# Attention and quantized feed-forward: three banks for the maxima, one for the value products, two buffers for the weights' share, and new places

### Which function is being tuned?

```python
def attn(q, k, v, Wq, bq, Wk, bk, Wv, bv, Wo, bo):
    proj = lambda x, W, b: (x @ W.T + b).reshape(B, -1, 16, 32).transpose(0, 2, 1, 3)
    qh, kh, vh = proj(q, Wq, bq), proj(k, Wk, bk), proj(v, Wv, bv)
    scores = jnp.einsum('bhqd,bhkd->bhqk', qh, kh) / math.sqrt(32)
    out = jnp.einsum('bhqk,bhkd->bhqd', jax.nn.softmax(scores, axis=-1), vh)
    return out.transpose(0, 2, 1, 3).reshape(B, -1, 512) @ Wo.T + bo

def fp4(x):                      # blocks of 16 along the last axis
    scale = jnp.maximum(jnp.max(jnp.abs(xb), axis=-1, keepdims=True) / 6.0, 1e-12)
    return GRID[jnp.searchsorted(MID, jnp.abs(xb / scale))] * jnp.sign(xb) * scale

x = x + attn(layernorm(x), ctx, ctx, Wq, bq, Wk, bk, Wv, bv, Wo, bo)
h = layernorm(x)
h = silu(fp4(h) @ fp4(w_gate).T) * (fp4(h) @ fp4(w_up).T)
x = x + fp4(h) @ fp4(w_down).T
```

### What does the change do?

The value products use one bank for all groups instead of two in turn, and each group's first value product waits for the heads of the group just before it. The bank that this frees becomes a third one for maxima. The weights' share has two buffers with a pair of semaphores each: a share is loaded in the slot before the one that quantizes it and stored in the slot after it. stack_low waits for the low part of the keys as well. The places of almost all units in all four slots are new. Of the places of the second to fourth slot only some are shown here.

```diff
@@ -58,104 +58,100 @@
 
 PLACES = (
     {
-        "max": (0.05, 0.05, 0.76, 1.84, 1.97, 2.64, 3.51, 4.2, 4.67, 5.64, 7.38, 7.6, 8.09, 8.77),
-        "shift": 10.23,
-        "pv": (10.48, 10.52, 13.95),
-        "inverse": (4.23, 5.82),
-        "heads": 6.15,
-        "heads_hi": 6.12,
-        "sum_lo": 10.01,
-        "k": (4.22, 6.36),
-        "k_lo": (5.22, 7.8),
-        "q": 8.0,
-        "q_lo": 8.45,
-        "v": (0.62, 9.28, 10.32),
-        "out": (0.89, 7.58),
-        "ctx": (1.32, 1.32, 4.66, 5.25),
-        "xt": (0.05, 2.49),
-        "xt_lo": (0.05, 2.97),
-        "norm": (8.5, 10.21),
-        "norm2": (8.68, 11.9),
+        "max": (0.33, 0.37, 0.51, 1.8, 1.99, 2.05, 4.01, 4.64, 4.69, 6.6, 6.7, 7.57, 8.2, 8.79),
+        "shift": 9.92,
+        "pv": (11.15, 13.92, 13.92),
+        "inverse": (1.59, 2.47),
+        "heads": 3.47,
+        "heads_hi": 6.91,
+        "sum_lo": 8.05,
+        "k": (3.01, 5.26),
+        "k_lo": (5.47, 7.13),
+        "q": 7.96,
+        "q_lo": 8.16,
+        "v": (1.16, 9.3, 9.64),
+        "out": (0.05, 10.75),
+        "ctx": (0.05, 6.03, 6.92, 11.12),
+        "xt": (0.05, 0.05),
+        "xt_lo": (0.1, 5.76),
+        "norm": (0.05, 1.32),
+        "norm2": (0.65, 1.88),
         "load": 2.6,
         "load_res": 6.6,
         "add_bias": 11.9,
-        "ffn_quant": (5.59, 7.15, 7.79, 8.77, 10.97, 11.67, 11.85, 11.9, 11.9, 11.9, 11.9),
-        "ffn_store": 11.6,
+        "ffn_quant": (4.81, 4.84, 6.4, 6.97, 8.82, 9.44, 9.81, 10.38, 10.99, 11.9, 11.9),
...
-        "max": (0.05, 0.4, 0.41, 0.64, 1.31, 2.76, 3.89, 4.52, 5.6, 7.36, 8.31, 8.56, 9.34, 9.49),
...
-        "pv": (11.71, 12.38, 12.38),
-        "inverse": (2.11, 2.46),
-        "heads": 3.34,
...
-        "k": (0.5, 3.3),
-        "k_lo": (1.11, 4.62),
...
-        "out": (0.39, 5.5),
-        "ctx": (0.05, 0.05, 3.66, 5.37),
...
+        "max": (0.05, 0.05, 0.15, 0.74, 1.36, 2.86, 3.79, 3.99, 5.73, 7.15, 8.21, 8.55, 9.04, 9.28),
...
+        "pv": (11.75, 12.84, 12.84),
+        "inverse": (2.39, 3.15),
+        "heads": 5.32,
...
+        "k": (0.05, 3.03),
+        "k_lo": (1.34, 4.97),
...
+        "out": (0.38, 5.68),
+        "ctx": (0.07, 0.07, 0.99, 5.0),
...
-        "max": (0.05, 0.05, 0.75, 1.75, 3.77, 3.78, 4.74, 5.19, 6.61, 7.73, 9.03, 9.34, 9.98, 10.36),
...
-        "pv": (11.5, 11.5, 12.21),
-        "inverse": (5.33, 8.85),
-        "heads": 10.37,
...
-        "k": (3.92, 7.74),
-        "k_lo": (6.4, 9.57),
...
-        "out": (5.43, 7.41),
-        "ctx": (0.05, 0.05, 0.05, 0.07),
...
+        "max": (0.05, 0.05, 1.01, 1.7, 2.25, 4.04, 4.69, 5.36, 6.56, 7.03, 7.68, 9.5, 9.51, 10.31),
...
+        "pv": (11.3, 11.68, 12.21),
+        "inverse": (5.64, 7.58),
+        "heads": 9.13,
...
+        "k": (5.16, 7.43),
+        "k_lo": (5.53, 9.19),
...
+        "out": (11.12, 11.66),
+        "ctx": (0.05, 0.53, 0.64, 0.65),
...
-        "max": (0.05, 0.05, 0.39, 0.42, 0.83, 1.47, 3.64, 4.54, 6.32, 6.92, 7.11, 7.35, 8.46, 8.8),
...
-        "pv": (8.45, 11.97, 12.66),
-        "inverse": (0.05, 0.48),
-        "heads": 1.65,
...
-        "k": (0.64, 6.92),
-        "k_lo": (3.14, 10.11),
...
-        "out": (1.84, 6.3),
-        "ctx": (0.05, 0.05, 0.05, 0.05),
...
+        "max": (0.05, 0.05, 0.05, 0.32, 0.37, 0.4, 3.62, 5.56, 6.03, 6.65, 6.9, 7.08, 8.38, 8.78),
...
+        "pv": (8.66, 12.75, 12.89),
+        "inverse": (0.26, 0.35),
+        "heads": 0.61,
...
+        "k": (1.19, 6.66),
+        "k_lo": (1.54, 7.33),
...
+        "out": (0.55, 2.42),
+        "ctx": (0.61, 0.61, 1.07, 3.43),
...
@@ -195,9 +191,12 @@
         add(at["sum_lo"], ("sum_lo", g - 1))
     if g in FFN_SLOTS:
         m = FFN_SLOTS.index(g)
-        add(0.11, ("ffn_load", m))
         add(at["ffn_quant"], *[("ffn_quant", m, n + 1) for n in range(QSTEPS)])
-        add(at["ffn_store"], ("ffn_store", m))
+    for m, slot in enumerate(FFN_SLOTS):
+        if g == (slot + 1) % NG and not (first and g == 0):
+            add(0.2, ("ffn_store", m if slot + 1 < NG else m - 3))
+        if g == (slot - 1) % NG and not (last and slot == 0):
+            add(0.3, ("ffn_load", m if slot else m + 3))
     if g == 1 and not first:
         add(at["out"], ("out", -1, 0), ("out", -1, 1))
     if g == 0 and not last:
@@ -230,7 +229,7 @@
 def start_units():
 
     units = [("load_x", 0), ("load_w", 0), ("load_ctx", 0), ("load_w", 1), ("load_w", 2), ("load_w", 3)]
-    units += [("norm", 0, 0), ("norm", 0, 1), ("norm2", 0, 0), ("norm2", 0, 1)]
+    units += [("ffn_load", 0), ("norm", 0, 0), ("norm", 0, 1), ("norm2", 0, 0), ("norm2", 0, 1)]
     units += [("split_w", 0)] + [("ctx", 0, c) for c in range(KC)] + [("split_w", 1), ("need_w", 0)]
     units += [("k", 0, 0), ("xt", 0, 0), ("k_lo", 0, 0), ("xt_lo", 0, 0), ("xt", 0, 1), ("k", 0, 1)]
     units += [("xt_lo", 0, 1), ("need_w", 1), ("k_lo", 0, 1), ("q", 0), ("mask_q", 0), ("q_lo", 0)]
@@ -244,7 +243,7 @@
 
 
 END_UNITS = [unit for place, unit in sorted(attend_units(NG - 1), key=lambda item: item[0]) if place >= 12]
-END_UNITS += [("inverse", 3, 0), ("inverse", 3, 1), ("heads", 3), ("heads_hi", 3), ("sum_lo", 3), ("out", 0, 0), ("out", 0, 1)]
+END_UNITS += [("ffn_store", 2), ("inverse", 3, 0), ("inverse", 3, 1), ("heads", 3), ("heads_hi", 3), ("sum_lo", 3), ("out", 0, 0), ("out", 0, 1)]
 
 
 def attention(nc, ctx, dram, ident, ln_consts, x1, ffn_raw, ffn_quant, batches):
@@ -292,7 +291,8 @@
     xt_part = [sb(f"xt_part{h}", [P, KC, SQ], F32R) for h in range(2)]
     res = sb("res", [QH, 2, D])
     share = F * D // (P * batches)
-    fw_share, fw_power = sb("fw_share", [P, share]), sb("fw_power", [P, share])
+    fw_share = [sb(f"fw_share{i}", [P, share]) for i in range(2)]
+    fw_power = sb("fw_power", [P, share])
     fw_scales = [sb(f"fw_{n}", [P, share // BLK]) for n in ("amax", "scale", "inv_scale")]
     stats = sb("stats", [QH, 2, 6])
     mean_var = sb("mean_var", [QH, 2, 2])
@@ -305,9 +305,9 @@
     shift_rows = [q[:, :, :].rearrange("p h q -> p (h q)").rearrange("p (m c) -> p m c", c=P) for q in qstack]
 
     score_bank = [bank(f"score_bank{i}") for i in range(2)]
-    max_bank = [bank(f"max_bank{i}") for i in range(2)]
+    max_bank = [bank(f"max_bank{i}") for i in range(3)]
     proj_bank = [bank(f"proj_bank{i}") for i in range(2)]
-    pv_bank = [bank(f"pv_bank{i}") for i in range(2)]
+    pv_bank = bank("pv_bank")
 
 
     names = ("score", "max", "shift", "k", "q", "v", "xt", "out", "pv")
@@ -336,7 +336,7 @@
     neg_zeroed = sem("neg_max_zeroed")
     head_mask_made = sem("head_mask_made")
     masked = sem("q_masked")
-    fw_loaded = sem("fw_share_loaded")
+    fw_loaded = [sem(f"fw_share_loaded{i}") for i in range(2)]
     small_loaded = sem("small_loaded")
     w_loaded = [sem(f"w_loaded{n}") for n in range(4)]
     w_hi_done = sem("w_hi_done")
@@ -346,7 +346,7 @@
     pads_zeroed = sem("pads_zeroed")
     ones_stacked = sem("ones_stacked")
     fw_steps = sem("fw_quant_steps")
-    fw_stored = sem("fw_share_stored")
+    fw_stored = [sem(f"fw_share_stored{i}") for i in range(2)]
     STACK_DMAS = 5 * HG
 
     def index_of(unit, b):
@@ -380,15 +380,15 @@
 
     def phases(engine, body):
 
-        body(0, start_units(), [None, None], [None, None])
+        body(0, start_units(), [None, None], [None] * 3)
         v_end = [("v", 0, 0, KT - 2), ("v", 0, 0, KT - 1)]
-        m_end = [("max", 0, 2 * MT - 1), ("shift", 0, 0)]
-        body(0, batch_units(True, False), list(v_end), m_end[::-1])
+        m_end = [("max", 0, 2 * MT - 2), ("max", 0, 2 * MT - 1), ("shift", 0, 0)]
+        body(0, batch_units(True, False), list(v_end), list(m_end))
         for b in range(1, batches - 1):
             body(b, batch_units(False, False), list(v_end), list(m_end))
         v_last = [("v", 0, 1, KT - 2), ("v", 0, 1, KT - 1)]
         body(batches - 1, batch_units(False, True), list(v_end), list(m_end))
-        body(batches - 1, END_UNITS, v_last, [None, None])
+        body(batches - 1, END_UNITS, v_last, [None] * 3)
 
     block = ctx.enter_context(nc.Block())
 
@@ -405,10 +405,10 @@
                     proj_last[proj % 2] = u
                     proj += 1
                 if kind in ("max", "shift"):
-                    out = max_bank[mx % 2]
-                    if max_last[mx % 2] is not None:
-                        freed(pe, max_last[mx % 2], b)
-                    max_last[mx % 2] = u
+                    out = max_bank[mx % 3]
+                    if max_last[mx % 3] is not None:
+                        freed(pe, max_last[mx % 3], b)
+                    max_last[mx % 3] = u
                     mx += 1
                 if kind == "k":
                     lo, hi = KSPLIT[u[2]], KSPLIT[u[2] + 1]
@@ -488,20 +488,20 @@
                     p = u[2]
                     reached(pe, exp_done, count(b, "score", t, p, HG - 1))
                     if p == 0:
-                        reached(pe, normalized, count(b, "sum", t - 2))
```

(150 more changed lines are left out.)

### What does the profiler show before the change?

The page is one execution under the profiler, slowest core; times in us unless marked ns, Lnnn a source line. Parts: engine busy times, 40 slices in busy tenths (PEclk is TensorE's granted clock), DMA queues, the critical chain, the costliest instruction groups (busy, mean ns, idle before and its releaser), DMA issues. The chain is left out here.

```text
span 2309.4 us, 44227 instructions
## 1 busy us (share of the span) xinstructions
PE 2176.8 (94%) x17252; PEld 1858.0 (80%) x17252; DVE 1803.6 (78%) x2979; ACT 756.7 (33%) x1549; POOL 198.8 (9%) x226
## 2 busy tenths in 40 slices
PE   5999999999999999999999999975999999999998
PEld 4888788788888888888888888844788888888886
DVE  4777777677767777777777777746999999999986
ACT  4434344344433443434334434332111111111111
POOL 1011111111101101111011011100000000000000
PEclk9999999999999999999999999987999999999999
DMA  5343434434344344343443443333000100100000
GB/s 160 102 117 89 117 90 116 123 89 122 93 112 122 88 121 109 98 120 94 118 125 88 125 117 91 91 120 111 20 28 32 36 27 32 36 27 32 32 19 28
DMA packets 124010, 197.22 MB, mean 85 GB/s; under 512 B 29776, under 2 KB 72272, under 8 KB 121280
## 3 DMA queue, kind: packets, MB, share of 16 engines
q1 hardware_dynamic: 123840, 194.86, 30.7%
HBM read 75.67 MB, written 23.33 MB: 43 GB/s over the span
## 5 line engine op out<-in xcount | busy, mean ns | idle before, releaser
L604 DVE TENSOR_REDUCE row_max<-max_bank 128x1 f32<-128x376 f32 (+1 forms) x896 | 455.8, 540 | 207.9 <-PE max_bank L469 203.3
L534 ACT ACTIVATE probs<-score_bank 125x448 f32<-125x448 f32 x768 | 391.1, 543 | 272.8 <-PE score_bank L483 268.0
L469 PE MATMUL max_bank<-k_high,q_masked 128*128 128x376 f32 (+1 forms) x896 | 287.4, 360 | 47.5 <-DVE row_max L604 44.8
L483 PE MATMUL score_bank<-qstack,kstack 103*128 103x224 f32 x1536 | 292.9, 283 | 8.2 <-DMA qstack<-q_part 5.1
L483 PEld LDWEIGHTS score_bank<-qstack,kstack 103*128 103x128 f32 x1536 | 254.4, 191 | 42.4 <-issue 30.2
L1103 PE MATMUL gate_bank<-ffn_gate_hi,f_xqt 128*128 128x512 f32 (+1 forms) x672 | 219.1, 387 | 8.1 <-DVE f_xqt L1209 8.1
L469 PEld LDWEIGHTS max_bank<-k_high,q_masked 128*128 128x128 f32 x896 | 155.8, 192 | 88.2 <-DVE row_max L604 65.7
L443 PE MATMUL proj_bank<-wv_hi,ctx_hi 128*128 128x256 f32 x768 | 218.6, 285 | 4.3 <-DVE wo_lo L692 4.3
L498 PE MATMUL pv_bank<-probs,values 125*32 125x224 f32 x3072 | 221.4, 360 | 0.0
L504 PE MATMUL pv_bank<-probs,ones 125*32 125x224 f32 x3072 | 217.4, 355 | 0.0
L443 PE MATMUL proj_bank<-wv_hi,ctx_lo 128*128 128x256 f32 x768 | 217.1, 283 | 0.0
(11 more groups left out here) (121 smaller groups left out, 4153.4 us busy)
## 6 DMA issues: line engine op xcount, KB each, us to landing
kstack<-k_high SPq DMA_DIRECT2D x512, 93.8 KB, 2.2
ctx_raw<-in_ctx SPq DMA_DIRECT2D x16, 1500.0 KB, 7.4
kstack<-k_low SPq DMA_DIRECT2D x256, 93.8 KB, 2.2
qstack<-q_part SPq DMA_DIRECT2D x768, 28.0 KB, 1.9
ffn_quant<-fw_share SPq DMA_DIRECT2D x48, 176.0 KB, 2.0
fw_raw<-ffn_quant SPq DMA_DIRECT2D x33, 256.0 KB, 4.1
xn<-in_x SPq DMA_DIRECT2D x16, 448.0 KB, 9.3
res<-in_x SPq DMA_DIRECT2D x16, 448.0 KB, 3.8
```

The source lines that it names most:

```text
L469: nc.tensor.matmul(out[:, 0:hi - lo], masked_columns[t % 2][:, m * P:(m + 1) * P], k_part[t % 2][0][:, lo:hi], start=True, stop=True).then ...
L483: last = nc.tensor.matmul(score_bank[j % 2][:, k * SQ:(k + 1) * SQ], kstack[t % 2][0:STK, j, kt * KW:kt * KW + P], qstack[t % 2][:, j, :], ...
L534: nc.scalar.activation(probs[p][:, j, :, :], score_bank[j % 2][0:KW, 0:2 * SQ].rearrange("p (k q) -> p k q", k=2), ACT.Exp, scale=float(DK ...
L604: nc.vector.tensor_reduce(row_max[:, m, kh:kh + 1], mbank[:, 0:KSPLIT[kh + 1] - KSPLIT[kh]], AX.X, ALU.max).then_inc(max_reduced, 1)
```

### How long did it take before?

| what | value |
|---|---|
| measured, median of 3 | 2312.49 us |
| the profiled execution's own time | 2311.2 us |
| its span | 2309.4 us |
| mean granted TensorE clock | 0.977 |
| PE (TensorE matmul) busy | 2176.8 us, 94% |
| DVE (VectorE) busy | 1803.6 us, 78% |
| ACT (ScalarE) busy | 756.7 us, 33% |
| POOL (GpSimd) busy | 198.8 us, 9% |
| PE max_bank, 896 matmuls (L469): idle before, of it for DVE row_max | 47.5 us, 44.8 us |
| DVE row_max reductions (L604), 896, mean | 540 ns |

### What was expected?

The prediction took TensorE to bound the attention part. Half of its 41.6 us of row_max waits, 21 us, plus about 4 us of clock gave 2312 - 25 = 2287 us, range 2262 to 2310.

### What happened to the run time?

The kernel now needs 2.7% less time.

The changed kernel took 2246.28 us (median of four runs, 2244.56 to 2250.86) against 2312.53 us for the kernel before (four runs now): ratio 0.9726, 95% interval 0.9696 to 0.9756. The prediction was 2287 us with a range of 2262 to 2310, so the kernel became faster as forecast, but by 66 us instead of 25. The profiled execution took 2250.86 us and its span is 2249.1 us.

A forecast was written before the change was run, and what follows sets the result against it.

The forecast's parts named there:

- its sum: Whole kernel: 21 us of TensorE's waits plus about 4 us of clock come off 2312, giving 2287 us.
- TensorE sets the time of the attention part: From 100 to 1500 us TensorE is busy 1354.35 of 1400 us; only about 46 us idle and lost clock can be won.
- Half of TensorE's 41.6 us of waits for row_max go: Maximum matmuls find both banks full, 41.6 us in 46 waits; half, 21 us, was taken as gain.
- The clock gives back 4 us: Clock lost after TensorE's idle gaps: about 4 us would return along with the shorter waits.
- The gap that it read: One 1.92 us TensorE wait: granted clock 0.63 in the next 4 us, about 1.5 us more lost.
- The third bank is what wins: A third bank lets TensorE run one more maximum ahead, one 539 ns reduction more of slack.
- The store no longer holds back the stacking copies: Store placed after the stacking copies should shorten VectorE's k_low wait, 52.1 us in 14 waits; no size given.
- The single value bank costs nothing: First value products: previous heads are placed at least two score steps earlier, so that wait should be about zero.
- The early load of the share is off the path: Earlier weight load removes 3.9 us of VectorE waits, off the path.
- The strongest way to the other side: Bunched VectorE work delays first value products, some 0.5 us in 64 groups plus clock: about 2325 us; slower's chance 0.09.

### Why was the prediction right in direction and less than half in size?

The main cause of the measured gain is where the store of the quantized weights stands in SyncE's queue. In the kernel before it stood ahead of the next slot's stacking copies, and the queue stood still at it until VectorE had done the last quantizing step: 197.6 us in 38 waits between 105 and 1420 us. The copies and the context load behind it were therefore late, so that the 1.5 MB context load went out only 1.7 to 2.7 us ahead of the next copies of k_low, the low part of the keys. These then took 6.2 to 9.4 us to land, where the median of all of them is 2.2. VectorE stood 2.5 to 5.4 us for them once per batch element, and TensorE 1.6 to 3.9 us behind it for VectorE's reduction of a maximum into row_max. After 11 of these 14 stalls the clock fell to 1.2 GHz. With the store alone moved behind the stacking copies of the next slot (with two buffers for the share, a wait for the low part of the keys in front of its copies, old banks and old places) the kernel took 2233.86 us against 2307.51, ratio 0.9698, as much as the whole change (0.9726). With the load alone moved a slot ahead, and the same two buffers and wait, it took 2306.33 us, ratio 1.0 with an interval of 0.9982 to 1.0019.

The step of the prediction that failed is its sum. It priced the third bank, with half of the waits and 4 us of clock, and gave the new place of the store no term. That the kernel became faster, as forecast, is owed to the term that the sum left out.

- TensorE sets the time of the attention part, and only its idle time and its clock can be won: right. The same 17252 matmuls ran, and with the store moved alone TensorE was busy 1295.71 of 1300 us, against 1255.32 in the same stretch before.
- Half of TensorE's 41.6 us of waits for row_max go: too small. 31 us of them went in the whole change, and all idle time of the span fell by 26.3 us, not 21. The cause was not the one given either: 36 of the 41.6 us stood in the 14 stalls behind the k_low copies.
- The clock gives back 4 us: this is the term that was mis-sized most. The gap that it read, 1.5 us of lost clock behind 1.92 us of idle time, was priced well, but the sum took only 4 us for the whole run; the stall comes once per batch element, and 14 x 1.5 is 21 us. TensorE's busy time for the same matmuls fell by 34.0 us. By the mean granted clock (0.977 to 0.987), 24 us of them are the clock's, an estimate, and the other 10 have no cause shown. The traces show where the clock was lost: between 105 and 1420 us it was at 1.2 GHz in 11 stretches of 3.4 to 6.8 us before, 51 us in all, each at one of the stalls, and in one stretch of 3.4 us in the changed kernel. The Trainium skill, "TensorE: Matmul & The Clock Gate", section "What's actually happening", says that "the default state is throttled, and activity releases the throttle"; the traces agree, with 0.50 in the windows that followed the idle ones at 268 to 272 us of the kernel before, and with 1.00 from 100 to 1400 us where the store alone was moved and the stall was absent.
- The third bank is what wins: wrong. Three banks for the maxima and one for the value products alone gave 2303.64 us against 2309.18, ratio 0.9976; TensorE's waits for row_max fell by 11.4 us, and those for the queries' copies and for k_low rose by 15.6 us. The third bank is needed for the new places, though: the whole change with two banks for each took 2410.91 us.
- The store no longer holds back the stacking copies, which should shorten VectorE's wait for k_low: the right mechanism, named and given no term in the sum. With the store alone moved that wait went from 52.1 us to nothing between 105 and 1420 us.
- In the whole change that wait fell only to 43.0 us. In the new order the k_low copies follow 1.0 to 1.6 us behind the context load (246.28 against 244.73 us in one batch element), so they land late again, 8.0 to 8.7 us after issue there. But TensorE waits only 8.4 us for k_low, in 7 waits. That the third bank and the new places hide the rest is argued from these rows, and no run took them apart one by one.
- The single value bank costs nothing: right. In no trace does a value product wait for the heads of the group before.
- The early load of the share is off the path: right. With the load ahead alone the ratio was 1.0, as above.
- The strongest way to the other side, new places that bunch VectorE's work: partly so. With the two buffers, the early load and the late store of the weights' share alone, old banks and old places, the kernel took 2236.97 us and its profiled span is 2233.1 us; with new banks and places besides the span is 2249.1 us. In the latter TensorE waits 0.67 us for row_max once per batch element, where VectorE makes three steps of the quantization in a row. From one context load to the next, a batch element, the two traces take 88.3 and 89.5 us, and that of the kernel before 93.5. The ratios, 0.9689 (0.9673 to 0.9705) and 0.9726 (0.9696 to 0.9756), overlap at their ends and were measured beside different runs of the kernel before. So banks and places gained nothing beyond the pipeline; in the traces they cost 1.2 us a batch element, and the ratios do not settle it.

The Trainium skill, "DMA: Bandwidth & Descriptors", section "Queues, rings and completion order", states that on each DMA engine descriptors are consumed in ring order and that the semaphore write of a transfer lands only after every earlier write of that engine. The traces agree: the k_low copies landed 7.6 to 8.4 us after issue when the context load was 1.8 us ahead of them and 2.2 to 2.5 us when it was 7.2 us ahead.

### What carries over to other kernels?

Read what the DMA-issuing queue itself waits for, not only who waits for its transfers: here a store that waited for a late result held back every transfer behind it, and a small copy that an engine needed soon fell behind a large load. Put such a store behind the urgent copies of the next stage and give it a buffer of its own. And price a gap of the matmul engine with the stretch of low clock that follows it, read over the whole trace: here busy time gave 34 of the 60 us between the two spans, for the same matmuls.

### What did the runs show of the hardware beyond what was expected?

- In one stall of the kernel before TensorE was busy 1.29 of the 4 us from 268 us on, and the granted clock was then 0.50 from 272 to 278 us, though TensorE was busy all of the time again from 274 us on.
- How long TensorE had idled did not decide alone whether the clock fell: in the kernel before it fell after a single wait of 1.72 us (at 1299 us), and not after two waits of 0.95 and 2.10 us (at 1390 to 1393 us).
- A 94 KB copy issued 1.7 to 2.7 us behind a 1.5 MB load on the same queue landed 6.2 to 9.4 us after issue, against a median of 2.2 us. Putting the load behind the copy moved the delay to the next transfer: VectorE then stood 60.2 us for a 176 KB load of which it had waited 3.9 us before.
